# Graph message layers on one Trainium2 core: one tile in 64 fetched row by row by SyncE, index and edge loads issued by ScalarE

**Profile.** One profiled execution on the slowest core, in us unless ns is written; L12 is line 12 of the kernel. 1 busy time (PEld: TensorE's weight loads), 2 busy tenths in 40 slices (PEclk: granted clock), 3 DMA queues, 4 the chain that ended last, 5 costly groups with the idle time before them and its releaser, 6 DMA issues.

```text
span 8922.7 us, 305646 instructions
## 1 busy us (share of the span) xinstructions
PE 5202.7 (58%) x103650; PEld 4789.9 (54%) x103650; DVE 6307.3 (71%) x24634; ACT 3112.3 (35%) x7461; POOL 6418.6 (72%) x6813
## 2 busy tenths in 40 slices
PE   3555555554566656665566666666666666666665
PEld 2444444443455556555555655555555566555664
DVE  7777777777766666666666666666666666666666
ACT  3444444444233333333343333333333333333333
POOL 5777777775477777777767777777766777777773
PEclk8666666666688888888888888888888878888888
DMA  4222222221111111111111111111111111111111
GB/s 70 43 43 44 43 43 43 43 44 35 47 36 36 36 36 37 36 36 36 33 40 37 36 36 36 36 36 36 36 34 40 36 36 36 36 36 36 37 36 46
DMA packets 423703, 349.07 MB, mean 39 GB/s; under 512 B 243373, under 2 KB 301645, under 8 KB 423375
## 3 DMA queue, kind: packets, MB, share of 16 engines
q0 software_dynamic: 212992, 220.23, 14.1%
q1 hardware_dynamic: 210639, 127.92, 5.3%
HBM read 307.66 MB, written 40.00 MB: 39 GB/s over the span
## 4 chain that ended last, share of the span: by engine, by line
POOL 64%; issue 25%; DVE 4%; PE 3%; DMA 2%; ACTq 1%; POOLq 1%; DVEq 0%; ACT 0%; SPq 0%
POOL rows_raw L455 64%; DMA rows_raw<-x_ext,idx 2%; PE ps L827 1%; DVE shared L1018 1%; PE ps L813 1%; DVE ps L1012 1%; ACTq L1356 1%; PE ps L800 1%; PE ps L730 0%; DMA idx<-in_src_cols 0%; DVE shared L996 0%; POOLq L321 0%; DVE p_raw L1007 0%; DVE agg_raw L1282 0%; DVEq L1356 0%
## 5 line engine op out<-in xcount | busy, mean ns | idle before, releaser
L455 POOL DMA_INDIRECT rows_raw<-q_table,idx x4992 | 4743.6, 950 | 1548.9 <-issue 1520.3
L912 PE MATMUL ps<-w_e,edge_f 128*128 128x64 bf16 x14976 | 1477.8, 215 | 2416.5 <-ACT hot_t L677 2409.8
L912 PEld LDWEIGHTS ps<-w_e,edge_f 128*128 128x128 bf16 x14976 | 946.0, 113 | 2504.3 <-ACT hot_t L677 2493.2
L455 POOL DMA_INDIRECT rows_raw<-x_ext,idx x1664 | 1587.1, 954 | 590.8 <-issue 586.5
L1282 DVE TENSOR_TENSOR agg_raw<-agg_raw,ps 128x128 f32 x4992 | 1398.8, 280 | 825.6 <-issue 533.5
L916 PE MATMUL ps<-shared,hot_t 128*128 128x64 bf16 x29952 | 1933.4, 215 | 0.0
L875 PE MATMUL ps<-shared 128*128 128x64 bf16 x29952 | 1598.0, 212 | 52.2 <-DVE agg_raw L1282 45.4
L916 PEld LDWEIGHTS ps<-shared,hot_t 128*128 128x128 bf16 x29952 | 1564.6, 113 | 0.0
L657 ACT ACTIVATE shared<-ps 128x512 bf16<-128x512 f32 x624 | 372.5, 597 | 3147.1 <-DVE ps L1318 3147.1
L1271 DVE TENSOR_SCALAR shared<-iota,relc 128x256 bf16<-128x256 bf16 x5016 | 1468.8, 293 | 0.0
L677 ACT COPY hot_t<-ps 128x512 bf16<-128x512 bf16 x2496 | 1384.2, 592 | 223.9 <-PE ps L891 220.4
(11 more groups left out here) (167 smaller groups left out, 4946.2 us busy)
## 6 DMA issues: line engine op xcount, KB each, us to landing
rows_raw<-q_table,idx POOLq DMA_INDIRECT x4992
edge_f<-e_parts SPq DMA_DIRECT2D x312, 192.0 KB
rows_raw<-x_ext,idx POOLq DMA_INDIRECT x1664
e_parts<-x_t_raw SPq DMA_DIRECT2D x104, 192.0 KB, 2.1
x_t_raw<-in_edge_t SPq DMA_DIRECT2D x104, 128.0 KB
q_table<-shared SPq DMA_DIRECT2D x75, 128.0 KB, 2.0
idx<-in_src_cols SPq DMA_DIRECT2D x416, 8.0 KB, 1.7
x_ext<-xs_t SPq DMA_DIRECT2D x2, 1617.0 KB, 22.3
```

The source lines that it names most:

```text
L455: nc.gpsimd.indirect_dma_start(dest[:, b, t, :], None, table, IndirectOffsetOnAxis(ap=idx[:, b, t:t + 1], axis=0)).then_inc(s, 16)
L912: nc.tensor.matmul(o, edge_f[:, b, h * H + t, :], w_e3[:, s, :], start=(s == 0), stop=False)
```

**Old kernel.**

- measured time, median of 3: 8920.92 us (8919.36 to 8926.19)
- profiled execution, its own time: 8924.49 us
- its span: 8922.7 us
- GpSimd (POOL) busy: 6418.6 us, 72%
- VectorE (DVE) busy: 6307.3 us, 71%
- TensorE (PE) busy: 5202.7 us, 58%
- ScalarE (ACT) busy: 3112.3 us, 35%
- chain that ended last: POOL 64%, issue 25%, DVE 4%, PE 3%, DMA 2%
- DMA engines: 14.1% by GpSimd's queue, 5.3% by the queue of SyncE

**Reference program.**

```python
x_i = x[dst]
x_j = x[src]                                   # gather by edge
m_in = jnp.concatenate([x_i, x_j, edge_attr], axis=1)
m = jax.nn.relu(m_in @ msg_w[l] + msg_b[l])
agg = jax.ops.segment_sum(m, dst, num_segments=n)
u_in = jnp.concatenate([x, agg], axis=1)
x = jax.nn.relu(u_in @ upd_w[l] + upd_b[l])
```

**Change tried.** In a message layer GpSimd gathers 63 of every 64 tiles. The last tile of the second iteration of each pair goes to a buffer of its own, `rows_x`: SyncE loads its 128 indices as a row (`row_idx`), reads them into registers 16 at a time and issues one transfer of 256 bytes for each edge. It begins a pair after all eight additions of the pair before. VectorE adds that half in two operations, 7 tiles and 1. ScalarE issues the `idx` and `edge_f` loads, two transfers each at the first and the third half of an iteration. GpSimd and VectorE loop over pairs of iterations; ScalarE peels its last iteration. The attention layer stays as it was.

```diff
             def edge(layer):
-                def load(i, first):
-                    g = held(sp, layer * ITERS + i)
-                    for b in range(2):
-                        if not first:
-                            for h in range(2):
-
-                                sp.wait_ge(s_rows[b][h], g * (16 * H))
-                        sp.dma_start(idx[:, b, :], src_cols[:, ds((i * 2 + b) * K, K)]).then_inc(s_idx[b], 16)
...
-                iterations(sp, ITERS, load)
+                def some_rows(k0, n):
+                    for k in range(k0, k0 + n, RG):
+                        at = load_rows(sp, row_regs, row_idx, k)
+                        for j in range(RG):
+                            sp.dma_start(rows_x[k + j:k + j + 1, :], q_table[ds(at[j], 1), :]).then_inc(s_rowx, 16)
+
+                def body(j, first, last):
+                    gp = held(sp, layer * PAIRS + j)
+                    if not first:
+                        sp.wait_ge(s_add, gp * 8)
+                        hold_waits(sp, s_past[4])
+                    sp.wait_ge(s_rowi, gp * 16 + 16)
+                    hold_waits(sp, s_past[4])
+                    some_rows(0, PART)
+                    if not last:
+                        sp.dma_start(row_idx[:, :], src_rows[:, ds((j + 1) * PART, PART)]).then_inc(s_rowi, 16)
...
# GpSimd
-                            gather(rows, q_table, b, h * H, h * H + H, s_rows[b][h])
+                            gather(rows, q_table, b, h * H, h * H + H - odd * b * h, s_rows[b][h])
...
# ScalarE
+                def load(i, b):
+                    act.dma_start(idx[:, b, :], src_cols[:, ds((i * 2 + b) * K, K)]).then_inc(s_idx[b], 16)
+                    act.dma_start(edge_f[0:3 * DE, b, :, :].rearrange("p t e -> p (t e)"),
+                                  e_parts[:, ds((i * 2 + b) * (K * PART), K * PART)]).then_inc(s_edge[b], 16)
...
                             if k == 0 and lag:
                                 part_hi(g4, q - 1)
+                            if k == 0 and q == 0:
+                                load(i, 1)
+                            if k == 0 and q == 2 and not last:
+                                load(held(act, i + 1), 0)
...
# VectorE
-                        dve.wait_ge(s_rows[b][h], g * 128 + 128)
-                        v.tensor_tensor(pre_bank(q), rows[:, b, h * H:h * H + H, :], pre_bank(q), ALU.add
-                                        ).then_inc(s_add, 1)
+                        n = H - 1 if q == 3 and odd else H
+                        add = v.tensor_tensor(pre_bank(q)[:, 0:n, :], rows[:, b, h * H:h * H + n, :],
+                                              pre_bank(q)[:, 0:n, :], ALU.add)
+                        if n < H:
+                            dve.wait_ge(s_rowx, gp * (16 * PART) + 16 * PART)
+                            add = v.tensor_tensor(pre_bank(q)[:, n, :], rows_x[:, :], pre_bank(q)[:, n, :], ALU.add)
+                        add.then_inc(s_add, 1)
...
+def load_rows(engine, regs, row_idx, at):
+
+    engine.load(regs, row_idx[0:1, at:at + RG])
+    return [engine.snap(r, min_val=0, max_val=N - 1) for r in regs]
```

More of the change, by code:

```diff
@@ L55 @@
 N_WE = 9
+RG = 16
+PAIRS = ITERS // 2
+ROWS_2 = 16 * (2 * H - 1)
 class Chain:
@@ L81, in held, with build @@
     return value if isinstance(value, int) else engine.snap(value)
-def build(nc, x, src_cols, dst_cols, dst_flat, dst_first, dst_last, edge_t, attn_l, attn_r,
+def build(nc, x, src_cols, src_rows, dst_cols, dst_flat, dst_first, dst_last, edge_t, attn_l, attn_r,
           w_ij, w_e, w_u, b_u, masks, out):
@@ L117, in build @@
         edge_f = sb("edge_f", [WR, 2, K, PART], BF16)
+        row_idx = sb("row_idx", [1, PART], I32)
+        rows_x = sb("rows_x", [PART, D])
         block_row = sb("block_row", [1, TILES + K], I32)
@@ L289, in build @@
         s_edge = [sem(f"s_edge{b}") for b in range(2)]
+        s_rowi = sem("s_rowi")
+        s_rowx = sem("s_rowx")
         s_relc = sem("s_relc")
@@ L413, in node @@
                 load_weights(n + 1)
+            row_regs = [sp.alloc_register(f"row{k}") for k in range(RG)]
             def edge(layer):
-                def load(i, first):
-                    g = held(sp, layer * ITERS + i)
-                    for b in range(2):
-                        if not first:
-                            for h in range(2):
-                                sp.wait_ge(s_rows[b][h], g * (16 * H))
-                        sp.dma_start(idx[:, b, :], src_cols[:, ds((i * 2 + b) * K, K)]).then_inc(s_idx[b], 16)
[L424 to L429, removed]
@@ L430, in edge @@
-                iterations(sp, ITERS, load)
+                sp.dma_start(idx[:, 0, :], src_cols[:, 0:K]).then_inc(s_idx[0], 16)
+                sp.dma_start(edge_f[0:3 * DE, 0, :, :].rearrange("p t e -> p (t e)"), e_parts[:, 0:K * PART]
+                             ).then_inc(s_edge[0], 16)
+                for u in range(GU):
+                    sp.wait_ge(s_qt[u], layer * (16 * GI) + 16 * (GI + 1))
+                hold_waits(sp, s_past[4])
+                sp.dma_start(row_idx[:, :], src_rows[:, 0:PART]).then_inc(s_rowi, 16)
@@ L432, in _ @@
+                body(0, True, False)
+                with sp.Fori(1, PAIRS - 1) as j:
+                    body(j, False, False)
+                body(PAIRS - 1, False, True)
             phases(sp, node, edge)
@@ L496, in edge, with gathers @@
                 hold_waits(pool, s_past[0])
-                def gathers(i, first):
-                    g = held(pool, layer * ITERS + i)
+                def gathers(g, odd, first):
                     for b in range(2):
@@ L508, in gathers, with pair @@
                                 hold_waits(pool, s_past[0])
-                            gather(rows, q_table, b, h * H, h * H + H, s_rows[b][h])
-                iterations(pool, ITERS, gathers)
+                            gather(rows, q_table, b, h * H, h * H + H - odd * b * h, s_rows[b][h])
+                def pair(j, first):
+                    g = held(pool, layer * ITERS + j * 2)
+                    gathers(g, 0, first)
+                    gathers(held(pool, g + 1), 1, False)
+                iterations(pool, PAIRS, pair)
             phases(pool, node, edge)
@@ L577, in _ @@
             mid0(2 * ITERS, -1)
+            for b in range(2):
+                act.wait_ge(s_eout[b], 16 * ITERS)
             def root(n):
@@ L661, in part_mid, with halves @@
                     nc.scalar.copy(msg[:, q % 2, 1, :, :], pre_bank(q)).then_inc(s_mid, 1)
-                def halves(i, first):
+                def load(i, b):
+                    act.dma_start(idx[:, b, :], src_cols[:, ds((i * 2 + b) * K, K)]).then_inc(s_idx[b], 16)
+                    act.dma_start(edge_f[0:3 * DE, b, :, :].rearrange("p t e -> p (t e)"),
+                                  e_parts[:, ds((i * 2 + b) * (K * PART), K * PART)]).then_inc(s_edge[b], 16)
+                def halves(i, first, last=False):
                     g = held(act, layer * ITERS + i)
@@ L678, in halves @@
                                            ).then_inc(s_tc, 1)
-                iterations(act, ITERS, halves)
+                halves(0, True)
+                with act.Fori(1, ITERS - 1) as i:
+                    halves(i, False)
+                halves(ITERS - 1, False, True)
                 g4 = held(act, layer * (4 * ITERS) + 4 * ITERS)
@@ L1294, in low, with halves @@
                                     ).then_inc(s_lo[q % 4], 1)
-                def halves(i, first):
+                def halves(i, gp, odd, first):
                     g = held(dve, layer * ITERS + i)
@@ L1316, in halves @@
                         dve.wait_ge(s_pre, g16 + 4 * (q + 1))
-                        dve.wait_ge(s_rows[b][h], g * 128 + 128)
-                        v.tensor_tensor(pre_bank(q), rows[:, b, h * H:h * H + H, :], pre_bank(q), ALU.add
-                                        ).then_inc(s_add, 1)
+                        if q < 3:
+                            dve.wait_ge(s_rows[b][h], g * 128 + 128)
+                        else:
+                            dve.wait_ge(s_rows[b][h], gp * ROWS_2 + (ROWS_2 if odd else 16 * H))
+                        n = H - 1 if q == 3 and odd else H
[5 more added lines that the diff above has]
+                        add.then_inc(s_add, 1)
                 for u in range(GU):
@@ L1328, in edge, with pair @@
                 prepare(0, nxt, 0, H)
-                iterations(dve, ITERS, halves)
+                def pair(j, first):
+                    gp = held(dve, layer * PAIRS + j)
+                    i = held(dve, j * 2)
+                    halves(i, gp, False, first)
+                    halves(held(dve, i + 1), gp, True, False)
+                iterations(dve, PAIRS, pair)
                 g4 = held(dve, layer * (4 * ITERS) + 4 * ITERS)
@@ L1387 @@
         "src_cols": src_p.reshape(TILES, PART).T,
+        "src_rows": src_p.reshape(TILES, PART)[4 * K - 1::4 * K].reshape(1, -1),
```

**Predicted.** GpSimd's row gathers were taken to bound the message layers: 78 fewer at 1.255 us save 98 us from about 8921 us, with SyncE's 74 us a pair staying under 79. Predicted 8825 us, range 8808 to 8900.

**Effect.** New time over old: 0.9894, so faster.

| | before | after |
|---|---|---|
| measured time, median | 8920.47 us (4 runs) | 8826.06 us (4 runs, 8820.24 to 8830.41) |
| ratio, 95% interval | | 0.9894 (0.9882 to 0.9906) |
| span of the profiled execution | 8922.7 us | 8828.6 us |
| packets of the instruction queue q14 | 33 | 853 |

The kernel is 94.4 us faster. The page of the changed kernel: first the chain that ended last, then the two groups that answer to the earlier trace rows (L479 is GpSimd's gather, L1364 VectorE's addition of the gathered rows), then VectorE's sum by destination (L1324).

The account below looks back on a forecast made before the run.

Parts of the forecast that it names:

- GpSimd sets the pace, and a gather less is 1.255 us less: Message layers: 4992 gathers at 1.255 us a tile, about 80 us a pair; 78 fewer take 98 us off.
- The rest of the change adds nothing to the time: Nothing else exceeds 79 us a pair, so nearly the whole 98 us comes through: 8825 us.
- ScalarE's transfers and the split addition are absorbed by VectorE's waits: Two halves in four pay 0.7 us out of VectorE's 1.2 us waiting; split addition a few tenths us a pair.
- SyncE needs 74 us for its 128 rows, against 79: Between pairs' last additions: 128 rows at 0.46 us, 59 us; register loads 12 us; latency some 3 us; under 79.
- The feared other side: SyncE rows at 0.545 us make 85 us a pair, 5 over today's 80; kernel about 9310 us; chance slower 0.29.

**Why the prediction was right.**

The main cause: GpSimd's indirect gathers set the pace of the message layers, each costs 0.95 us busy and 0.30 us until the next, and the change takes 78 of 4992 away. That is 78 x 1.255 = 98 us by the rows of before; the kernel went from 8920.47 to 8826.06 us, 94.4 us. The interval of the ratio (0.9882 to 0.9906) reaches from 84 to 105 us, so the 3.5 us between the sum and the measurement can't be told from nothing.

- **"GpSimd sets the pace, and a gather less is 1.255 us less"**: right. With the changed kernel complete, SyncE's rows included, but all 64 tiles of a pair gathered by GpSimd, the kernel took 8926.9 us, within 0.1% of before. With 62 instead of 63 gathers it took 8731.18 us, another 95 us less.
- **"The rest of the change adds nothing to the time"**: right. With ScalarE's loads and the loops over pairs alone the kernel took 8919.42 us, 0.9995 of before.
- **"ScalarE's transfers and the split addition are absorbed by VectorE's waits"**: right as to the time, but the bill was incomplete. I had counted 0.7 us in two of four halves and a few tenths for the addition, some 3 us a pair. With the loads and loops alone VectorE's waiting for gathered rows fell from 768.6 to 409.7 us, 4.6 us a pair. The split addition cost none of it: with the rows on SyncE too, and all gathers kept, the waiting was 410.8 us. The term that I had missed is the jump back of VectorE's loop, now twice as long: 2.3 us of silence at each of its 72 jumps. The stretch there is 4.61 us, where the loop over single iterations had 1.99 us twice a pair; the changed loop has 1.60 in its middle, so I estimate 2.2 us more a pair. ScalarE's transfers cost what I had counted: its first copy starts 1.18 us after the start of its relu (5070.11 to 5071.29) and not 0.49 as before (5015.39 to 5015.88). The two make 5.0 us by this estimate, near the 4.6 measured; no run took loops and transfers apart. The margin was wide enough, 9.9 us a pair, so the missed term cost no time.
- **"SyncE needs 74 us for its 128 rows, against 79"**: right in direction, but two terms were mis-sized and one was missing, and part of it is luck. A row was estimated at 0.46 us from loads that move many partitions, with 0.34 to 0.36 us an issue; a single-row issue takes 0.225 us and a row 0.41. Register loads were put at 1.48 us for each 16, from VectorE's idle gap; on SyncE a group costs 2.0 us beyond its rows. The first was too high and the second too low: together 66.6 us from the first register load to the last row instead of 71. Missing was SyncE's own jump back, 2.4 us of silence, which fell where SyncE would have waited anyway. With 160 rows a pair it did not, and the pair took 86.7 us.
- **The feared other side, that a row costs 0.545 us, so that SyncE needs 85 us a pair and the kernel takes 9310 us**: it did not happen, since the row costs 0.41 us. Its mechanism is real: with 160 rows a pair SyncE was 52% of the chain that ended last and the kernel took 9392.45 us.

On the jump back, the Trainium skill, in "Runtime: NRT & Kernel Launch", section "Instruction fetch mechanics", says that an engine's instruction memory is small (512 instructions on most engines), is filled ahead in sequence only, and that a taken branch to code outside its window waits for a fetch. For VectorE the trace agrees: it records some 260 instructions in a loop of one iteration and some 520 in one of a pair, the silence is there only in the latter, and the instruction queue's packets rose from 33 to 853. The limit of 512 it does not confirm: SyncE's loop, with some 410 recorded instructions, has the silence too (2.4 us).

**What to carry to other kernels.**

Where one engine's row of equal instructions is the chain that ended last, its pace times the number taken away is the gain, as long as every other engine's work for the same period stays under the period; check the helper hardest, because past its limit the loss is far larger than the gain (here 1.1% won at 128 rows a pair, 5.2% lost at 160). Price a small transfer from an issue of the same shape: here one row took 0.225 us to issue where many-partition loads took 0.35. Work that hides in a margin still uses it up, and so does a longer loop body; look at how long the waited-for engine is waited for after the change, not only at the time.

**What the runs showed of the hardware that was not expected.**

- A longer loop can cost 2.3 us at each jump back. VectorE's loop of two iterations had this gap at each of its 72 jumps in the trace, its loop of one iteration never. SyncE's loop of 128 rows has one too, 2.4 us (median of 69); in the kernel with 160 rows it lies in the chain. Without the rows SyncE's loop is short, and the gap is 0.12 us. The instruction queue moved 33 packets before, 478 with VectorE's long loop but no rows, and 853 with both. In the changed kernel such a packet starts 0.94 to 1.32 us after each of VectorE's 72 jumps and 0.85 to 1.22 us after each of SyncE's 69, which ties the silence to the fetch of instructions. No run put VectorE's short loop back by itself.
- The view put VectorE's 4.61 us at the jump down to TensorE, although VectorE's own register loads began only 2.4 us into it, and the sums that it needed had been done since 5068.24. Where an engine's own sequencer is late, the gap is its own, whatever the view names.
- The time of a gather did not react to anything tried: 949 to 950 ns with 9984 or 12,480 small transfers of SyncE beside it, or none.
- Reading 8 registers from SBUF took VectorE's sequencer 0.60 us, two such loads 1.2 us at the start of a half. In the kernel before the first one starts during the addition (at 5004.8, the addition runs from 5004.71 to 5005.40), and the second ends at 5006.4, so the idle gap of 1.48 us after the addition shows only a part of what the loads take. SyncE's read of 16 registers at once took 1.14 to 1.31 us.
